# A stack of cross attentions on eight cores: the first attention rebuilt on 32-row score tiles, and the wide output projection in three rounded terms

### What does this kernel compute?

```python
# 1. grouped-query attention: 32 query heads and 8 key heads of 8 features, 256 x 256 scores a head
out = softmax((x@Wq+bq)(ctx@Wk+bk)^T / sqrt(8) + mask) (ctx@Wv+bv)
x = layer_norm(out@Wo + bo + x) * gamma + beta
# 2. twice: wide cross attention, 16 heads of 128 features, one learned key and value beside ctx
h = layer_norm(x)
x = x + softmax(q(h) k(ctx)^T / sqrt(128)) v(ctx) @ wo + bo
# 3. x = x + gelu(layer_norm(x)@w_fc1 + b_fc1) @ w_fc2 + b_fc2
# 4. single-head attention with gate alpha, then latent attention and its MLP
```

### What was edited?

The first stage gets its own function. Its work is 32 units of one head position each: a score matmul reads 32 rows of the tensors in which the high and the low parts of a head lie stacked, so that no `Qz` is zeroed. The first two groups are projected straight into that form, with widened weights; the selection matrices serve the later ones. The sums come from matmuls with a matrix of ones, spread over the rows that need them, instead of ScalarE's accumulation. The out projection, its residual and the norm stand in the same block, and the two parts of the context are cast in it too. The order of the loads changes, and GpSimd's weight work is placed between the units.

In the wide stage ctxT and wo get high and low parts, and the output projection three float32r products instead of a float32 one; ScalarE and GpSimd split wo, ScalarE and VectorE split ctxT.

```diff
+class ContextParts:
+    def __init__(self, k, cT):
+        self.nc, self.cT = k.nc, cT
+        self.parts = [k.sb(f"cT_{part}", [P, KC, S], F32R) for part in ("high", "low")]
+        self.high_ready = k.sem("cT_high_ready")
+        self.ready = k.sem("cT_parts_ready")
+    def scalar(self, act):
+        self.nc.scalar.copy(self.parts[0][:, :].rearrange("p c s -> p (c s)"),
+                            self.cT[:, :].rearrange("p c s -> p (c s)")).then_inc(self.high_ready, 1)
+    def gpsimd(self, pool):
+        pool.wait_ge(self.high_ready, 1)
+        self.nc.gpsimd.tensor_tensor(self.parts[1][:, :].rearrange("p c s -> p (c s)"),
+                                     self.cT[:, :].rearrange("p c s -> p (c s)"),
+                                     self.parts[0][:, :].rearrange("p c s -> p (c s)").bitcast(F32), ALU.subtract
+                                     ).then_inc(self.ready, 1)
+def gqa_attention(k, X, xT, cT, g_w, first_w, sel, g_wo, biases, copies, mask, rows, ident, ones_at, ones, loaded,
+                  load, load_act, prepare, prepare_more, between, context):
+    nc = k.nc
+    J, G, FD = 4, 4, 8
+    HALF = G * J
+    UNITS = KC * HALF
+    SM = 4
+    RECENT = 8
...
+    J0, J1, T0, T1, C0 = psJ[:, 0], psJ[:, 1], psT[:, 0], psT[:, 1], psC[:, 0]
+    JOBS = [("k", 0, J0, "dve", -1), ("q", 0, J1, "dve", -1), ("k", 1, T0, "dve", -1), ("q", 1, T1, "dve", -1),
+            ("v", 0, C0, "dve", -1), ("raw k", 0, J0, "dve", 0), ("raw q", 0, J1, "dve", 1), ("ks", 1, J0, "act", 3),
+            ("qs", 1, J1, "dve", 4), ("raw q", 1, J0, "dve", 6), ("ks", 2, J1, "act", 7), ("qs", 2, J0, "dve", 9),
+            ("ks", 3, J1, "act", 10), ("qs", 3, J0, "act", 12)]
+    FIRST = 5
+    HIGH = [job for job in JOBS if job[0] in ("k", "q", "raw k", "raw q")]
...
+    def unit(i):
+        return (0, i // J, i % J) if i < HALF else (1, i % G, i // G - J)
+    def copier(i):
+        return "dve" if i % 8 in (1, 4, 6) else "act"
...
+            def score(i):
+                c, g, j = unit(i)
+                n = c * G + g
+                for kind in "kq":
+                    pe.wait_ge(*freed_by(named(kind, n) if n < 2 else named(kind + "s", n // 2)))
+                if i >= 2:
+                    pe.wait_ge(maxed, NT * (i - 1))
+                own = slice(32 * j, 32 * (j + 1))
+                for t in range(NT):
+                    ins = nc.tensor.matmul(psS[:, i % 2, t * S:(t + 1) * S], stacked["q"][own, n, t * P:(t + 1) * P],
+                                           stacked["k"][own, n, :], start=True, stop=True, tile_position=(32 * j, 0))
+                ins.then_inc(scored, 1)
+            def context_of(c, j):
+                last = HALF - 1 if c == 0 else HALF + G * (j + 1) - 1
+                for engine in ("act", "dve"):
+                    copied(pe, engine, last)
+                if j == 0:
+                    if c == 0:
+                        pe.wait_ge(*freed_by(named("v", 0)))
+                    else:
+                        for kind in ("ks", "qs"):
+                            pe.wait_ge(*freed_by(named(kind, 3)))
+                for st in range(NT):
+                    for g in range(G):
+                        i = J * g + j if c == 0 else HALF + G * j + g
+                        nc.tensor.matmul(sums_bank(c)[32 * g:32 * g + 32, 0:S], ones_at[:, 32 * j:32 * (j + 1)],
+                                         PT[:, slot(i), st, :], start=(j, st) == (0, 0),
+                                         stop=(j, st) == (J - 1, NT - 1), tile_position=(0, 32 * g))
+                for st in range(NT):
+                    for g in range(G):
+                        i = J * g + j if c == 0 else HALF + G * j + g
+                        ins = nc.tensor.matmul(context_bank(c)[32 * g:32 * g + 32, 0:S], Vpad[:, st, G * c + g, j, :],
+                                               PT[:, slot(i), st, :], start=(j, st) == (0, 0),
+                                               stop=(j, st) == (J - 1, NT - 1), tile_position=(0, 32 * g))
+                if c == 1 or j == J - 1:
+                    ins.then_inc(pv_done, 1)
+            def output(c):
+                for t in range(NT):
+                    if c == 0:
+                        if t == 0:
+                            pe.wait_ge(attended, NT)
+                        nc.tensor.matmul(psC[:, t, 0:D], ones, rows["bo"], start=True, stop=False)
+                        nc.tensor.matmul(psC[:, t, 0:D], ident, X[:, t, :], start=False, stop=False)
+                    else:
+                        pe.wait_ge(attended, NT + t + 1)
+                    ins = nc.tensor.matmul(psC[:, t, 0:D], xT[:, c, t * P:(t + 1) * P], g_wo[:, c, :],
+                                           start=False, stop=(c == KC - 1))
+                    if c == KC - 1:
+                        ins.then_inc(out_done, 1)
...
+            for job in JOBS[0:4]:
+                make(job)
+            score(0)
+            make(JOBS[4])
+            score(1)
+            for i in range(UNITS + 2):
+                if i + 2 < UNITS:
+                    score(i + 2)
+                if i < UNITS:
+                    turn(i)
+                for job in jobs_at(i):
+                    make(job)
+                if HALF + 1 <= i <= HALF + J:
+                    context_of(0, i - HALF - 1)
+                if i >= HALF + 5 and i % G == 1:
+                    context_of(1, (i - HALF - 5) // G)
+                if i == HALF + 11:
+                    wait_loaded(pe, "out")
+                    output(0)
+            output(1)
...
+            def exponentials(i):
+                for t in range(NT):
+                    act.wait_ge(maxed, NT * i + t + 1)
+                    nc.scalar.activation(Sm[:, i % SM, t, :], Sm[:, i % SM, t, :], ACT.Exp,
+                                         bias=nmax[:, i % SM, t:t + 1], scale=-1.0).then_inc(exped, 1)
+            def copy_turned(i):
+                act.wait_ge(turned, i + 1)
+                if i >= HALF + RECENT:
+                    act.wait_ge(pv_done, 2 + (i - HALF - RECENT) // G)
+                nc.scalar.copy(PT[:, slot(i)].rearrange("p t q -> p (t q)"), psT[:, i % 2]
+                               ).then_inc(pt_ready["act"], 1)
...
+            def top(i):
+                dve.wait_ge(scored, i + 1)
+                if i >= SM:
+                    dve.wait_ge(turned, i - SM + 1)
+                for t in range(NT):
+                    nc.vector.tensor_tensor_reduce(Sm[:, i % SM, t, :], psS[:, i % 2, t * S:(t + 1) * S],
+                                                   mask[:, t, :], -1.0, 3.4e38, ALU.add, ALU.min,
+                                                   nmax[:, i % SM, t:t + 1]).then_inc(maxed, 1)
...
+            def invert(c, t):
+                dve.wait_ge(pv_done, 1 if c == 0 else 1 + J)
+                q = slice(t * P, (t + 1) * P)
+                nc.vector.reciprocal(R[:, c, q], sums_bank(c)[:, q]).then_inc(R_ready, 1)
+            def attend(c, t):
+                dve.wait_ge(R_ready, c * NT + t + 1)
+                q = slice(t * P, (t + 1) * P)
+                nc.vector.tensor_tensor(xT[:, c, q], context_bank(c)[:, q], R[:, c, q], ALU.mult
+                                        ).then_inc(attended, 1)
...
+            for t in range(NT):
+                dve.wait_ge(out_done, t + 1)
+                ins = nc.vector.bn_stats(stats[:, t, :], psC[:, t, 0:D])
+            link(ins)
+            for t in range(NT):
+                ins = nc.vector.bn_aggr(mv[:, t, :], stats[:, t, :])
+            link(ins)
+            nc.vector.tensor_scalar(ve[:, :], mv[:, :, 1], 1e-6, None, ALU.add).then_inc(small, 1)
+            for t in range(NT):
+                ins = nc.vector.scalar_tensor_tensor(out=centred[:, t, :], in0=psC[:, t, 0:D], scalar=mv[:, t, 0:1],
+                                                     in1=rows["gamma"], op0=ALU.subtract, op1=ALU.mult)
+            dve.wait_ge(sd_ready, 1)
+            nc.vector.reciprocal(rstd[:, :], sd[:, :]).then_inc(small, 1)
+            dve.wait_ge(small, 4)
+            for t in range(NT):
+                nc.vector.scalar_tensor_tensor(out=X[:, t, :], in0=centred[:, t, :], scalar=rstd[:, t:t + 1],
+                                               in1=rows["beta"], op0=ALU.mult, op1=ALU.add)
...
-    WO_RING = 4
+    WO_RING = 3
...
+    def high_wo(self, act, g, o_done):
+        act.wait_ge(self.wo_in[g % 2], 16 * (g // 2 + 1))
         if g >= self.WO_RING:
-            sp.wait_ge(o_done, g - self.WO_RING + 1)
-        sp.dma_start(self.wo[:, g % self.WO_RING].rearrange("p h n -> p (h n)"), self.wo_dram[g]
-                     ).then_inc(self.wo_in[g % self.WO_RING], 16)
+            act.wait_ge(o_done, g - self.WO_RING + 1)
+        self.nc.scalar.copy(self.wo[:, g % self.WO_RING, 0], self.wo_full[:, g % 2]).then_inc(self.wo_high, 1)
+    def low_wo(self, pool, g):
+        pool.wait_ge(self.wo_high, g + 1)
...
```

(110 more changed lines are left out.)

297 lines of the change are left out of this document (267 added, 30 removed).

### What does the profiler show before the change?

How to read it: one execution, slowest core, us unless ns; L and a number is a source line. 1 busy time by engine, 2 the same in 40 slices (tenths; PEclk the granted TensorE clock), 3 DMA queues, 4 the chain that set the end, 5 groups by cost and what they waited for, 6 DMA issues and landing times. The chain is left out here.

```text
span 350.4 us, 6283 instructions; the slowest of 8 cores (344.0 to 350.4 us)
## 1 busy us (share of the span) xinstructions
PE 298.1 (85%) x2208; PEld 257.7 (74%) x2208; DVE 212.8 (61%) x561; ACT 186.8 (53%) x512; POOL 124.8 (36%) x165
## 2 busy tenths in 40 slices
PE   2385999876889999999888999999988987888756
PEld 1284866544879999999677999999977765675445
DVE  4399888737478667676437766667731033778320
ACT  2049988815366555665524656656544241487242
POOL 9208422005373665658207566553400021000000
PEclk9998799995899999999969999999999999999978
DMA  7998840005269599657405725720110000600000
GB/s 195 261 347 309 234 156 4 1 2 182 67 177 308 194 306 345 206 166 242 139 2 156 262 95 176 245 62 0 54 67 2 0 1 0 242 0 2 0 2 15
DMA packets 10800, 45.77 MB, mean 131 GB/s; under 512 B 1169, under 2 KB 2065, under 8 KB 9362
## 3 DMA queue, kind: packets, MB, share of 16 engines
q1 hardware_dynamic: 7746, 30.09, 26.5%
q0 software_dynamic: 2592, 14.68, 13.0%
q10 hardware_dynamic: 432, 0.61, 0.7%
HBM read 45.24 MB, written 0.13 MB: 129 GB/s over the span
## 5 line engine op out<-in xcount | busy, mean ns | idle before, releaser
L1077 ACT ACTIVATE wide_psS<-wide_psS,wide_nmax 128x257 f32<-128x257 f32 x64 | 28.4, 444 | 50.4 <-DVE wide_nmax L1133 50.4
L795 POOL TENSOR_TENSOR wide_qkv<-wide_qkv_full,wide_qkv 128x768 fp32r<-128x768 f32 x22 | 40.0, 1841 | 16.7 <-DMA wide_qkv_full<-in_qkv 14.8
L900 POOL TENSOR_TENSOR wide_v<-wide_v_full,wide_v 128x512 fp32r<-128x512 f32 x16 | 20.5, 1280 | 54.5 <-ACT wide_v L1071 54.5
L512 ACT ACTIVATE gqa_Sm<-gqa_Sm,gqa_nmax 128x256 f32<-128x256 f32 x64 | 31.7, 498 | 3.5 <-DVE gqa_nmax L585 3.4
L989 PE MATMUL wide_psS<-wide_qk 128*128 128x258 f32 x192 | 31.0, 295 | 0.4 <-DVE wide_Pr L1143 0.4
L1012 PE MATMUL wide_psC<-wide_PT,wide_v 128*128 128x256 f32 x192 | 30.8, 296 | 0.0
L1116 DVE SCALAR_TENSOR_TENSOR wide_qk<-wide_psQ,cols,wide_qk 128x512 fp32r<-128x512 f32 x32 | 23.9, 745 | 11.1 <-ACT wide_qk L1064 11.1
L1022 PE MATMUL wide_psO<-wide_wo,wide_ctxT 128*128 128x256 f32 x128 | 30.3, 379 | 0.0
L1133 DVE TENSOR_REDUCE wide_nmax<-wide_psS 128x1 f32<-128x257 f32 x64 | 24.3, 418 | 8.0 <-PE wide_psS L989 8.0
L1064 ACT ACTIVATE wide_qk<-wide_psQ,cols 128x512 fp32r<-128x512 f32 x32 | 22.0, 688 | 13.0 <-PE wide_psQ L952 12.4
L1143 DVE TENSOR_SCALAR wide_Pr<-wide_psS,wide_rec 128x256 f32<-128x256 f32 x64 | 28.0, 480 | 1.1
(11 more groups left out here) (242 smaller groups left out, 721.7 us busy)
## 6 DMA issues: line engine op xcount, KB each, us to landing
wide_qkv_full<-in_qkv SPq DMA_DIRECT2D x16, 768.0 KB, 5.8
wide_qkv<-in_qkv POOLq DMA_DIRECT2D x11, 768.0 KB, 6.4
wide_wo<-in_wo SPq DMA_DIRECT2D x16, 256.0 KB, 4.5
wide_qkv_last<-in_qkv POOLq DMA_DIRECT2D x5, 768.0 KB, 4.8
value_rows<-in_bv SPq DMA_DIRECT2D x2, 1024.0 KB, 16.1
learned_value_rows<-in_bias_v SPq DMA_DIRECT2D x2, 1024.0 KB, 19.0
mlp_w<-in_w_fc SPq DMA_DIRECT2D x2, 1024.0 KB, 12.6
mlp_w<-in_mlp_w SPq DMA_DIRECT2D x2, 1024.0 KB, 6.6
```

The costliest lines, as they stand in the source:

```text
L512: ins = nc.scalar.activation(Sm[:, n % SM, columns], Sm[:, n % SM, columns], ACT.Exp, bias=nmax[:, n % SM, j:j + 1], scale=-1.0, accum_out ...
L795: pool.tensor_tensor(self.qkv[g % self.QKV_RING][:, 1, piece], self.qkv_full[:, g % 2, piece], self.qkv[g % self.QKV_RING][:, 0, piece].bi ...
L1077: nc.scalar.activation(psS[:, n % RING, 0:KS], psS[:, n % RING, 0:KS], ACT.Exp, bias=nmax[:, n % 4:n % 4 + 1], accum_out=sums[:, h % 2, qt ...
```

### What were the times without the change?

| what | us |
|---|---|
| median of 3 runs | 351.51 (350.68 to 352.32) |
| the profiled execution | 352.3 |
| its span on the slowest core | 350.4 |
| busy in that span: PE / DVE / ACT / POOL | 298.1 / 212.8 / 186.8 / 124.8 |
| 104 to 160 us (wide stage), 56 us: PE / DVE / ACT / POOL busy | 55.16 / 40.21 / 33.36 / 33.19 |

### What was expected?

The first stage was taken to delay all behind it, its loop shared by ScalarE, VectorE and TensorE, the wide stage TensorE-bound. 9 - 3 + 3 + 5 + 2 = 16 us, so 351.5 becomes 335.5 us; 327 to 344 in 8 of 10 cases.

### What happened to the run time?

New time over old: 1.0289, so slower.

| what | before | after |
|---|---|---|
| median, us | 351.91 | 363.01 |
| after over before | | 1.0289 (1.0208 to 1.0370) |
| span of the slowest core in the profiled execution | 350.4 | 360.3 |
| busy there: PE / DVE / ACT / POOL | 298.1 / 212.8 / 186.8 / 124.8 | 308.3 / 211.4 / 192.6 / 139.1 |

What follows compares the result with a forecast made beforehand.

Steps and rivals of the forecast that it cites:

- Start: First stage up to the first masked maximum: widened projections bring it from 23.7 us to about 15 us, 9 us gained.
- late selection matrices: First stage: asked for near 8 us, they land near 22 us, but TensorE needs them in unit 3; 3 us given back.
- Loop: First stage, first maximum to last exponential, 45 us: accumulator reads (5 us) go, ScalarE takes more copies; 3 us gained.
- Tail: Last exponential to first wide norm, 14.4 us: about 9 us without transposed reciprocals, one block boundary and separate norm passes; 5 us gained.
- Wide layers: Wide stage, bound by TensorE: output projection gives 3 us back, the ends of both layers lose about 1 us; net 2 us gained.
- The projection itself: Wide stage's output projection: twelve rounded products take 1.42 us a pair instead of 1.60 us; 3 us over 16 pairs.
- The named way to end slower: Added ctxT split makes VectorE bound both wide layers: 19 us lost against 14 us won, 356 us; slower overall given 0.03.

### Why was the prediction wrong?

The prediction was 335.5 us, faster by 16 us. Measured: 363.0 against 351.9 us, and by the ratio of 1.0289 (1.0208 to 1.0370) slower by some 10 us.

**The main cause.** In the first stage's loop TensorE became the engine that sets the pace, and the first wide layer got a second job for GpSimd and the DMA queues. On the slowest core the loop took 59.2 us after 44.8 us (+14.4 us, some 5 us of it behind a fall of TensorE's clock), the first wide layer 95.5 after 88.9 us (+6.6 us); the earlier start (-6.5 us) and the shorter tail (-4.0 us) were won, a little less than forecast, and everything later was even.

**Start: 9 us were forecast, 7.5 us came in the median of cores (22.4 to 14.9 us), 6.5 us on the slowest (23.7 to 17.2 us).** The first maximum near 15 us was right for the median, 2 us early for the slowest core. The 3 us that the forecast gave back for late selection matrices fall behind that maximum, in the loop. The selection matrices were used at 26.7 us on the slowest core, not near 22 us, because their load was issued at 13.4 us, behind the query weights.

**Loop: 3 us gain were forecast, 9.6 us loss came on cores at full clock (44.6 to 54.2 us), 14.4 us on the slowest. This step failed.** It named TensorE as one of three engines that share the loop, but weighed only ScalarE's accumulator reads against its copies. It never added up what TensorE gets. The profile before had the warning: in that loop TensorE was busy for 37.6 of 44.6 us, close to VectorE's 39.9 and ScalarE's 39.4 us. After, TensorE had 52.1 us in 54.2 us, and the other two 36.0 and 39.5 us. VectorE's idle time for scores went from 2.1 to 12.5 us. The sums, which the forecast gave no price on TensorE, are matmuls as wide as the context's own. With the sums of three of four head positions left out the loop took 50.7 us (51.5 us at most on cores at full clock), and with the first half of the out projection moved behind it as well 47.8 us, at unchanged VectorE and ScalarE work. That shows 3.5 and 2.9 us of the 9.6 us. The other 3.2 us were not isolated. As estimates, there are candidates enough: two of the seven groups of sums in the loop were still made, at the same rate 1.4 us; the float32 projections of later queries and keys now run in the loop (3.1 us busy); and the scores come in more and smaller groups. A unit's two score matmuls hold TensorE for 0.43 us (53.31 to 53.74 us on core 4), the four of a step before held it for 0.48 us (55.22 to 55.70 us there), and 32 units stand in place of 16 steps: 6 us more of TensorE's time.

By the Trainium skill's page Perfetto Trace Analysis, in Optimization Strategy, a kernel can have several regimes in which the most-contended engine changes. The trace agrees: before, VectorE was busiest in this loop (39.9 us of 44.6 us) and TensorE in the wide stage (55.16 of 56 us). What the change added is that it turned the order within the loop itself, to 52.1 us of TensorE in 54.2 us.

The 32-row score tiles gave TensorE nothing either. The weights of the second 32-row score matmul of a unit were loaded 0.11 us after those of the first; with 128 rows, before, it was 0.11 to 0.12 us from each to the next. By the Trainium skill's page TensorE: Matmul & The Clock Gate, in Why this matters for your kernels, a matmul with 32 rows alone takes as long as one with 128, and the gain comes only from tiles that run concurrently. These numbers agree: both matmuls of a unit use the same 32 rows, so nothing runs beside them.

**The clock: 5 us on three of eight cores were not forecast.** A loss of 3 us to the late selection matrices was, but not what followed it. On two of the three cores TensorE stood for them by the records, on the third only 0.9 us for VectorE. On the slowest core TensorE stood 2.3 us for them; then the granted clock was 0.50 (1.2 GHz) in the stretch from 30 to 34 us, where a core that had not waited was at 1.00 (2.4 GHz) and ran 25 matmuls instead of 14. Those cores' loops took 59 us, the others' 54.2 us, and the slowest core is what is measured. With the matrices asked for first no loop took longer than 55.8 us; but the query weights then landed later (a wait of 7.1 for 3.7 us), the first maximum moved from 14.9 to 18.3 us, and the kernel stayed at 1.0294 (1.0248 to 1.0339). Before, the clock fell in the loop too, on all eight cores (0.50 from 34 to 39 us on the slowest, TensorE busy for 3.7 of those 5 us), and the loops took 44.3 to 44.8 us. There it cost little: the core on which it stood at 0.50 for half as long (27.9 to 31.4 us) took 44.3 us, 0.5 us less than the slowest. TensorE had time to spare.

**Tail: 5 us gain were forecast, 4.0 us came (14.9 to 10.9 us).** The step held. It might have been more without two reciprocals of 128x128 sums at 0.96 us each between the last context and the last product.

**Wide layers: 2 us gain were forecast, 8.5 us loss came in the median of cores (8.0 in the first, 0.5 in the second). This step failed too, by what it left out.** The diff moves the second layer's value rows, two 1 MB loads and a GpSimd subtraction of 4.6 us, from the first stage into the first wide layer. There TensorE waited, on the slowest core, 2.9 us for the low parts of two pairs' weights, which GpSimd made late after it had itself stood for their loads (2.1 us in one case), and 2.9 us for the last head's learned key, which GpSimd cast behind its new job. With only the value rows back both waits went, but for at most 1.1 us of the first, and the layer took 90.2 us, not 96.5 us, the kernel 1.0150 (1.0101 to 1.0198) of the time before. That shows 6.3 of the 8.0 us. How much of it is the loads' and how much the subtraction's was not isolated.

The projection itself was priced well: 1.44 us a pair measured, 1.42 us forecast, 1.63 us before (from the first of its weight loads to the next group's). The gain never reached the clock on the wall: with one float32 product the second layer took 87.7 us, as with three terms, and with the value rows out of the way the first took 90.0 against 90.2 us. Where its 0.19 us a pair went, to the added splits or to the longer chain at a layer's end, was not isolated. The other 1.5 us of the first layer were neither: on the slowest core its first query product started 6.5 us after the norm and not 5.1 us, as the first keys no longer run beside the norm of the first stage.

**The named way to end slower,** VectorE as the bound of the wide layers at 356 us, did not happen. The time lay on that side, from other causes: VectorE's added work fitted.

### What carries over to other kernels?

Before work goes from one engine to another, add up the busy time of the engine that receives it, in that stage: 37.6 of 44.6 us is no room for 14 us more. Price everything in the diff, the moved loads and side jobs as well: a 4.6 us GpSimd job with 2 MB of loads, harmless in one stage, cost 6.3 us in the next, and going back alone halved the loss. Work whose result is wanted only at the end belongs behind a loop that its engine bounds: 2.9 us of loop went, and the tail grew by 0.6 us in the median, though by over 3 us on two cores whose clock had fallen there.

### What did the runs show of the hardware?

- Sixteen records of 32-column, 256-element float32 matmuls in four column positions, which are eight products, started within 0.89 us; with as many for the context, a group took 1.87 us. The records came in fours, one for each column position, 7 ns apart, and each four 0.22 us after the last. In the output projection before, single 128-column float32 records of the same length also came 0.22 us apart. So the four positions ran side by side, and still the sums were no small item in a loop of 1.7 us a unit (54.2 us for 32).
- A reciprocal of 128x128 out of PSUM took 0.96 us, a multiplication of the same shape 0.29 us. By the Trainium skill's page VectorE: DVE Perf Modes, in First, the fixed hardware budget, the reciprocal is an iterative division with a repeat count of 8; the numbers agree in direction, at 3.3 times the multiplication.
- In the kernel after and five of its edits TensorE stood for the selection matrices 17 times for 1.35 to 3.6 us, and 16 times the granted clock fell to 0.50, within the stop or soon behind it; one core that stood 1.5 us kept 1.00. Of nine that stood 0.3 to 0.8 us none lost it behind the stop. One core, which had only stood 0.9 us for VectorE by the records, fell to 0.50 all the same. With the matrices asked for first all eight stayed at 1.00 from 26 to 41 us. Seven cores of these runs fell for a shorter stretch, from between 16.7 and 23.4 us on, with no such stop before it, and their loops took 1.5 to 2.1 us longer than those at full clock. So the long stop is shown as what mostly came before the long fall; what the chip counts is not.
